# A segmented LSTM: places 0 to 7 projected once, two sets of gate banks four steps earlier, another form of the last comparison

### Which function is being tuned?

```python
def _L0_cond_ref(x, h0, Wx, Wh, b):
    N, T, D, H = (64, 128, 256, 256)
    Hdim = h0.shape[1]
    xW = jnp.einsum('ntd,dg->ntg', x, Wx) + b
    def step(carry, xw_t):
        prev_h, prev_c = carry
        a = xw_t + prev_h @ Wh
        i = jax.nn.sigmoid(a[:, :Hdim])
        f = jax.nn.sigmoid(a[:, Hdim:2 * Hdim])
        o = jax.nn.sigmoid(a[:, 2 * Hdim:3 * Hdim])
        g = jnp.tanh(a[:, 3 * Hdim:])
        next_c = f * prev_c + i * g
        next_h = o * jnp.tanh(next_c)
        return ((next_h, next_c), next_h)
    c0 = jnp.zeros_like(h0)
    _, hs = jax.lax.scan(step, (h0, c0), jnp.swapaxes(xW, 0, 1))
    return jnp.swapaxes(hs, 0, 1)
x = x + _L0_cond_ref(x, cond_1024, L0_cond_Wx, L0_cond_Wh, L0_cond_b)
return x
```

### Which lines change?

- Places 0 to 7 no longer get a coarse projection. Their full projection (hi, cross and lo products) is made first, in steps 2 to 7, eight products a step; then that of places 8 to 15, in steps 8 to 16. There are 96 such products instead of 112.
- The coarse steps 8 to 15 (places 0 to 7 of the second sweep) inject xw_hi, the high part in float32, through eye_scaled, instead of the f16 copy. In step 8 the o bank is injected between the gate matmuls of the step.
- The products of h0 with Wh's low part, which used to be part of each full tile, are made by themselves in step 17 and added to xw_lo in step 18. The eight f16 copies of the later coarse tiles are gone.
- For tiles that are complete before step 7, and from step 8 on, ScalarE cuts a tile one step after its last product and VectorE the step after that, as before; tiles complete in step 7 are cut by ScalarE in that step, and VectorE cuts the tiles of steps 6 and 7 at the end of step 8.
- Two sets of gate banks are used in turn from step 20, not from step 24.
- The comparison at the end is four operations of one kind (now - tolerance <= before, now + tolerance >= before, for c and h), counted in four matmuls of 128 columns, instead of difference, two bounds and their product, counted in one of 261. The output of place 13 is taken from the third sweep, so the last step makes none, and the last store is one fewer.
- VectorE casts x_hi and makes x_lo ahead of a coarse copy in steps 1 and 2, not behind it.

Hunks that only add constants, tensors or semaphores, and helpers that go with them, are cut.

```diff
...
@@ -98,14 +100,21 @@
 MAIN = steps_of(PLAN, 0, 0, False)
 REST = steps_of(GENERAL, len(MAIN), len(PLAN), True)
-ALL_FULL = next(s.t for s in MAIN if not s.coarse and s.place < HALF)
-for s in MAIN[ALL_FULL:]:
-    s.bank_set = (s.t - ALL_FULL) % 2
+FIRST_FINE = next(s.t for s in MAIN if not s.coarse)
+OPENS_FINE = next(s.t for s in MAIN if not s.coarse and s.place == 0)
+for s in MAIN[FIRST_FINE:]:
+    s.bank_set = (s.t - FIRST_FINE) % 2
+for s in MAIN:
+    s.projection = "full" if not s.coarse else "high" if s.sweep > 0 and s.place < HALF else "coarse"
+for s in REST:
+    s.projection = "full"
+HIGH_FROM = next(s.t for s in MAIN if s.projection == "high")
 LAST_SWEEP = len(PLAN) - 1
 MEET = PLAN[LAST_SWEEP][2] - 1
 MEETS = next(s for s in MAIN if s.sweep == LAST_SWEEP - 1 and s.place == MEET)
-for s in MAIN[MEETS.t + 1:]:
+for s in MAIN[MEETS.t:-1]:
     s.output = True
+MAIN[-1].output = False
 EXACT = [s for s in MAIN + REST if not s.fresh]
 for number, s in enumerate(EXACT):
     s.h_count = number + 1
@@ -116,8 +125,8 @@
     s.hat_needed = max([u.hat_count for u in HATS if u.place == s.place and u.sweep < s.sweep], default=0)
-FULL_FROM = {next(s.t for s in MAIN if not s.coarse): REGIONS,
-             next(s.t for s in MAIN if not s.coarse and s.place < HALF): 2 * REGIONS}
+
+FULL_FROM = {FIRST_FINE: 2 * REGIONS}
 WLO_PIECES = 8
 WLO_AT = 4
 W_PIECES = 2 * BLOCKS
@@ -125,14 +134,27 @@
-COARSE, FULL = ([(half, r, full) for half in (1, 0) for r in range(REGIONS)] for full in (False, True))
+COARSE = [(1, r, False) for r in range(REGIONS)]
+FULL = [(half, r, True) for half in (0, 1) for r in range(REGIONS)]
 TILES = COARSE + FULL
 NUMBER = [(FULL if full else COARSE).index((half, r, full)) + 1 for half, r, full in TILES]
-
-PRODUCTS = [(tile, kind, k) for tile in range(REGIONS, len(TILES)) for kind in (("hi", "lo", "cross") if TILES[tile][2] else ("hi",))
-            for k in range(BLOCKS)]
-STEP_PRODUCTS = [0,0]+[4]*4+[7]*9+[6]*5+[3]
+START = REGIONS
+
+
+def products(tile, *kinds):
+    return [(tile, kind, k) for kind in kinds for k in range(BLOCKS)]
+
+
+
+PRODUCTS = (products(START, "hi", "cross") + products(START + 1, "hi", "cross") + products(START + 2, "hi", "cross")
+            + products(START, "lo") + products(START + 1, "lo") + products(START + 2, "lo")
+            + [product for tile in range(START + 3, len(TILES)) for product in products(tile, "hi", "cross", "lo")])
+STEP_PRODUCTS = [0, 0] + [8] * 6 + [6] * 3 + [5] * 6
 assert sum(STEP_PRODUCTS) == len(PRODUCTS)
+LAST_OF_TILE = ("lo", BLOCKS - 1)
+AT_ONCE = HIGH_FROM - 1
+H0_REST_AT = len(STEP_PRODUCTS)
+H0_REST_TILE = len(TILES)
 def products_of(t):
@@ -140,12 +162,15 @@
     return PRODUCTS[before:before + STEP_PRODUCTS[t]] if t < len(STEP_PRODUCTS) else []
-def tiles_done(t, full):
-
-    return [tile for tile, kind, k in (products_of(t - 1) if t > 0 else [])
-            if TILES[tile][2] == full and k == BLOCKS - 1 and kind == ("cross" if full else "hi")]
-
-
+def tiles_done(t):
+
+    return [tile for tile, *which in products_of(t) if tuple(which) == LAST_OF_TILE]
+
+
+def tiles_to_cut(t):
+
+    late = tiles_done(t - 1) if t > 0 and t - 1 < AT_ONCE else []
+    return late + (tiles_done(t) if t == AT_ONCE else tiles_done(t - 1) if t > AT_ONCE + 1 else [])
@@ -155,11 +180,8 @@
 FIRST_PRODUCTS = [(0, tile) for tile in range(5)] + [(1, 0), (1, 1), (1, 2), (0, 5), (1, 3), (0, 6), (1, 4), (0, 7), (1, 5), (1, 6), (1, 7)]
-LATER_COARSE = [tile for tile in range(REGIONS, len(TILES)) if not TILES[tile][2]]
-for tile in LATER_COARSE:
-    COPIES["act" if NUMBER[tile] % 2 else "dve"].append((tile, WHOLE))
-COARSE_FROM = {1: (range(REGIONS), FEW), HALF // 2: (range(REGIONS), REST_OF_HALF), HALF: (LATER_COARSE, WHOLE)}
-STORES = ((14, 16), (0, 4), (4, 8), (8, 12), (12, 13), (13, 14))
+COARSE_FROM = {1: (range(REGIONS), FEW), HALF // 2: (range(REGIONS), REST_OF_HALF)}
+STORES = ((13, 16), (0, 4), (4, 8), (8, 12), (12, 13))
 GENERAL_STORES = ((0, 4), (4, 8), (8, 12), (12, 14), (14, 15), (15, 16))
...
@@ -343,7 +360,7 @@
             engine.wait_ge(s_verdict, 1)
             agreeing = engine.alloc_register("agreeing")
             engine.reg_load(agreeing, verdict[0:1, 0:1])
-            engine.br_lt(agreeing, P, on_true="general_" + name, on_false="agreed_" + name)
+            engine.br_lt(agreeing, VIEWS * P, on_true="general_" + name, on_false="agreed_" + name)
             nc.switch_bb("agreed_" + name, parent=opened[name])
...
@@ -482,10 +499,7 @@
                     if t == 2:
                         cut_coarse(3, REST_OF_HALF)
                         nc.scalar.activation(eye_scaled[:, :], eye_sb[:, :], ACT.Copy, scale=full_scale[:, 0:1]).then_inc(s_eye, 1)
-                    for tile in tiles_done(t, full=False):
-                        if (tile, WHOLE) in COPIES["act"]:
-                            cut_coarse(tile, WHOLE)
-                    for tile in tiles_done(t, full=True):
+                    for tile in tiles_to_cut(t):
                         cut_tile(tile)
             with general_path(act, "act"):
@@ -545,6 +559,18 @@
                 else:
                     coarse_copied(pe, (before,), WHOLE)
+            def h0_rest():
+
+                take_bank(H0_REST_TILE)
+                pe.wait_ge(s_wlo, WLO_PIECES)
+                to = tile_psum(H0_REST_TILE)[:, 0]
+                for r in range(REGIONS):
+                    for k in range(BLOCKS):
+                        for part in range(PARTS - 1):
+                            done = nc.tensor.matmul(to[:, r * ROWS:(r + 1) * ROWS], wh_lo[:, k, r], h0_parts[:, part, k * ROWS:(k + 1) * ROWS],
+                                                    start=(r == k == part == 0), stop=False, skip_group_check=True)
+                done.then_inc(s_h0_rest, 1)
+
             def high_product(tile, k):
                 half, r, full = TILES[tile]
                 pe.wait_ge(s_wxhi["dve"], k + 1)
@@ -553,15 +579,14 @@
                 pe.wait_ge(s_xhi[half][k], 1)
                 return product(tile_psum(tile), wx_hi, r, x_hi, half, k, start=(k == 0))
-            def initial(tile, parts_and_weights):
+            def initial(tile):
                 pe.wait_ge(s_h0, 2 + PARTS)
                 for k in range(BLOCKS):
-                    for parts, w in parts_and_weights:
-                        for part in range(parts):
-                            done = nc.tensor.matmul(tile_psum(tile)[:, 0, 0:ROWS], w[:, k, TILES[tile][1]],
-                                                    h0_parts[:, part, k * ROWS:(k + 1) * ROWS], start=False, stop=False,
-                                                    skip_group_check=True)
+                    for part in range(PARTS):
+                        done = nc.tensor.matmul(tile_psum(tile)[:, 0, 0:ROWS], wh_hi[:, k, TILES[tile][1]],
+                                                h0_parts[:, part, k * ROWS:(k + 1) * ROWS], start=False, stop=False,
+                                                skip_group_check=True)
                 return done
             def project(tile, kind, k):
@@ -578,39 +603,47 @@
                 else:
                     pe.wait_ge(s_wxlo, k + 1)
                     done = product(tile_psum(tile), wx_lo, r, x_hi, half, k)
-                if k == BLOCKS - 1 and kind == ("cross" if full else "hi"):
-                    if half == 0 and not full:
-                        done = initial(tile, ((1, wh_hi),))
-                    elif half == 0:
-                        pe.wait_ge(s_wlo, WLO_PIECES)
-                        done = initial(tile, ((PARTS, wh_hi), (PARTS - 1, wh_lo)))
-                    done.then_inc(s_tile if full else s_coarse_tile, 1)
+                if (kind, k) == LAST_OF_TILE:
+                    if half == 0:
+                        done = initial(tile)
+                    done.then_inc(s_tile, 1)
             IFG0, IFG1, O = range(GATE_BANKS)
+            def inject_bank(s, bank):
+
+                regions = (*R_IFG, R_O)[bank]
+                parts = {"coarse": ((eye_coarse, xw_coarse),), "high": ((eye_scaled, xw_hi),),
+                         "full": ((eye_scaled, xw_hi), (eye_scaled, xw_lo))}[s.projection]
+                if s.projection == "high" and s.t == HIGH_FROM:
+                    pe.wait_ge(s_eye, 1)
+                    pe.wait_ge(s_xwhi, NUMBER[START + regions[-1]])
+                last_user = s.t - 2 if FIRST_FINE + 2 <= s.t < len(MAIN) else s.t - 1
+                if s.t != FIRST_FINE + 1:
+                    pe.wait_ge(s_sig_o if regions is R_O else s_tanh_g[bank], last_user + 1)
+                for n, (eye_part, part) in enumerate(parts):
+                    nc.tensor.matmul(gate_psum(s, bank)[:, 0:len(regions) * COLS], eye_part[:, :],
+                                     part[:, s.place, regions[0]:regions[-1] + 1].rearrange("p r c -> p (r c)"),
+                                     start=(n == 0), stop=False, skip_group_check=True)
```

(102 more changed lines are left out.)

### What did one profiled run look like?

One profiled execution on the slowest core, in us unless ns is written; L12 is line 12 of the kernel. 1 busy time (PEld: TensorE's weight loads), 2 busy tenths in 40 slices (PEclk: granted clock), 3 DMA queues, 4 the chain that ended last, 5 costly groups with the idle time before them and its releaser, 6 DMA issues.

```text
span 158.7 us, 6276 instructions; the slowest of 8 cores (154.3 to 158.7 us)
## 1 busy us (share of the span) xinstructions
PE 145.0 (91%) x2450; PEld 121.5 (77%) x2450; DVE 111.8 (70%) x565; ACT 91.2 (57%) x434; POOL 16.9 (11%) x33
## 2 busy tenths in 40 slices
PE   6179978989999999999999999999999999999970
PEld 2024725658778777789889999999999999999960
DVE  1149497999899788775776676676577577686786
ACT  3030576867777867764746556566565555464450
POOL 6055130000000000000000000000002212212111
PEclk9956999999999999999999999999999999999998
DMA  3999200000000000000000000000000002010020
GB/s 61 262 174 286 46 0 6 2 0 4 0 4 2 0 4 0 4 2 4 0 6 4 0 4 4 0 6 6 0 4 21 22 0 71 6 65 8 4 84 17
DMA packets 2484, 4.74 MB, mean 30 GB/s; under 512 B 528, under 2 KB 1040, under 8 KB 2448
## 3 DMA queue, kind: packets, MB, share of 16 engines
q1 hardware_dynamic: 2448, 4.27, 10.9%
HBM read 3.22 MB, written 1.05 MB: 27 GB/s over the span
## 4 chain that ended last, share of the span: by engine, by line
PE 83%; DVE 9%; issue 5%; ACT 2%; DVEq 0%
PE psum L619 37%; PE psum L607 20%; PE psum L538 18%; PE psum L531 7%; DVE xw_coarse L725 2%; PE psum L562 1%; DVE prod L806 1%; DVE prod L801 1%; ACT sig_if L467 1%; ACT tanh_c L476 1%; DVE x_lo L730 1%; DVE c L811 1%; DVE h_hat L760 1%; DVE ones L718 0%; DVE apart L939 0%
## 5 line engine op out<-in xcount | busy, mean ns | idle before, releaser
L619 PE MATMUL psum<-h_hat,wh_hi 128*128 128x64 f16 x848 | 53.7, 193 | 1.0 <-DVE h_hat L760 1.0
L467 ACT ACTIVATE sig_if<-psum 128x128 f32<-128x128 f32 x106 | 29.8, 282 | 32.3 <-PE psum L619 32.0
L619 PEld LDWEIGHTS psum<-h_hat,wh_hi 128*128 128x128 f16 x848 | 39.0, 97 | 2.4 <-DVE h_hat L760 1.8
L619 PE MATMUL psum<-h_hat,wh_lo 128*128 128x64 f16 x544 | 40.1, 192 | 0.0
L801 DVE TENSOR_TENSOR prod<-sig_if,c 128x64 f32<-128x64 f32 x104 | 23.2, 223 | 22.7 <-ACT sig_if L467 22.7
L607 PE MATMUL psum<-xw_hi,eye_scaled 128*128 128x192 f32 (+1 forms) x102 | 32.9, 324 | 0.7 <-ACT tanh_g L469 0.7
L476 ACT ACTIVATE tanh_c<-c 128x64 f32<-128x64 f32 x104 | 21.0, 249 | 16.3 <-DVE c L811 16.3
L619 PEld LDWEIGHTS psum<-h_hat,wh_lo 128*128 128x128 f16 x544 | 29.3, 97 | 0.0
L607 PE MATMUL psum<-xw_lo,eye_scaled 128*128 128x192 f32 (+1 forms) x102 | 27.7, 273 | 0.0
L469 ACT ACTIVATE tanh_g<-psum 128x64 f32<-128x64 f32 x106 | 24.7, 233 | 0.0
L806 DVE TENSOR_TENSOR prod<-sig_if,tanh_g 128x64 f32<-128x64 f32 x106 | 23.1, 218 | 0.0
(11 more groups left out here) (84 smaller groups left out, 169.2 us busy)
## 6 DMA issues: line engine op xcount, KB each, us to landing
wx_raw<-Wx SPq DMA_DIRECT2D x2, 512.0 KB, 7.6
x_sb<-x SPq DMA_DIRECT2D x2, 512.0 KB, 8.4
wh_raw<-Wh SPq DMA_DIRECT2D x4, 256.0 KB, 9.6
y<-y_sb SPq DMA_DIRECT2D x3, 256.0 KB, 2.5
y<-y_sb SPq DMA_DIRECT2D x1, 128.0 KB, 1.9
y<-y_sb SPq DMA_DIRECT2D x2, 64.0 KB, 1.9
eye_sb<-eye SPq DMA_DIRECT2D x1, 64.0 KB, 8.3
bias_sb<-bias SPq DMA_DIRECT2D x1, 4.0 KB, 8.9
```

The source lines that it names most:

```text
L467: nc.scalar.activation(sig_if[:, m].rearrange("p f c -> p (f c)"), gate_psum(s, m)[:, 0:2 * COLS], ACT.Sigmoid, scale=unscale).then_inc(s_ ...
L619: done = nc.tensor.matmul(gate_psum(s, bank)[:, at * COLS:(at + 1) * COLS], weights[:, k, r], state[:, k, first:first + COLS], start=False ...
```

### How fast was the old version?

| | before |
|---|---|
| time, median of 3 runs | 160.37 us (160.31 to 160.46) |
| the profiled execution's own time | 160.47 us |
| span of its slowest core (core 1) | 158.7 us |
| spans of the 8 cores | 154.3 to 158.7 us |
| PE busy | 145.0 us (91% of the span) |
| DVE busy | 111.8 us (70%) |
| ACT busy | 91.2 us (57%) |
| granted TensorE clock, core 1, mean | 0.976 |
| chain that ended last | PE 83%, DVE 9%, issue 5%, ACT 2% |

### Faster or slower?

Slower: a run takes 1.5% more time than it did.

| | before | after |
|---|---|---|
| time | 160.36 us (160.31 to 160.46, 4 runs) | 162.78 us (162.08 to 163.33, 4 runs) |
| ratio after / before | | 1.0147 (95% interval 1.0105 to 1.0188) |
| spans of the 8 cores | 154.3 to 158.7 us | 157.0 to 161.2 us |
| PE busy, slowest core | 145.0 us | 146.9 us |

A forecast was written before the change was run, and what follows sets the result against it. Until step 20 TensorE (about 2.41 us a step) and VectorE (near 2.4) were taken to compete as bounds; +2.1 - 1.4 - 0.85 = -0.15 us gave 160.2 us, 8 times in 10 between 158.6 and 162.2.

The forecast's parts named there:

- work moved forward: Steps 1 to 19: eight products a step from step 2 and three new waits; step 20 begins +2.1 us later.
- two bank sets: The four steps from 20 to 24: 11.5 us become one of 2.9 and three of 2.41, -1.4 us.
- the end: Final comparison: two dependent VectorE operations fewer, none beside GpSimd's addition, reduction half as wide; about -0.85 us.
- the strongest way to the other side: Waits of steps 3, 5, 9 cost tenths more; TensorE, idle in steps 17 to 19, loses clock: 162.3 us; slower 0.36.
- The waits that it named: Step 3 for x_lo's second block, 4.1 us; step 5 for a bank, 4.0; step 9 after three cuts, 3.2 to 3.5.

### Why was the prediction wrong?

The prediction said 160.2 us, no change to speak of, by the sum +2.1 for work moved forward, -1.4 for two bank sets and -0.85 for the end. The kernel took 162.78 us against 160.36, ratio 1.0147 (1.0105 to 1.0188), and that is outside its range of 158.6 to 162.2 us. Two steps of it failed. The sum had no term for TensorE's granted clock, which cost 1.75 us, and its term for the work moved forward was 1.2 us too small (2.1 said, 3.3 measured).

**What made the kernel slower.** Moving the projection forward lets step 20 begin 3.3 us later, of which two waits of TensorE are 2.1 us; the two bank sets and the end give back 1.64 and 0.93 us; and the fall of the clock adds 1.75 us. Taking away the fall of the clock alone brought the ratio from 1.0147 to 1.0038, taking away the two waits alone to 1.0012, and both together to 0.9914. So neither is the whole cause: the waits are the larger cost, but they stood in the sum, and the clock is the largest part of what the prediction missed.

**The step that failed: the granted clock, left out of the sum.** Once the projection was made by step 16, TensorE had 1.72 us of work in the 2.14 us of step 17 and 1.36 us in those of step 18 (before, it was busy without a gap in steps 10 to 19). Behind that the granted clock fell to the lower of its two levels, 1.2 GHz instead of 2.4, just where steps 19 and 20 are full of TensorE work: on the slowest core step 20 took 4.61 us where the same step takes 2.55 us at the full clock. With 11 dummy matmuls in steps 17 to 19 and nothing else changed, the clock stayed at 1.00 on all eight cores through steps 17 to 22 and the ratio to the kernel before fell from 1.0147 to 1.0038: 0.0109 of 160.36 us, or 1.75 of the 2.4 us, uncertain by about 0.9 us. The windows say the same: without the filling steps 19 to 24 took 0.4 to 2.4 us more, by core. The prediction named this loss, together with a few tenths more on each wait, as the strongest way to the other side and put that at 162.3 us, but kept it out of the sum. Its condition was right in kind and not in size: it had TensorE idle for over half of steps 17 to 19, and the clock fell though it was idle for only 0.42 and 0.78 us of 2.14 in steps 17 and 18.

The Trainium skill bears on this, in "TensorE: Matmul & The Clock Gate". Part 1 says that "the default state is throttled, and activity releases the throttle", and that the phase of the gate is not tied to the kernel; "A second HAM failure mode: psum-queue depth-cycling" tells of short idle times between groups of matmuls, frequent enough to make the clock go back and forth between its levels. The trace agrees: on core 1 no idle time of steps 17 and 18 was longer than 0.56 us, the clock came back while TensorE was busy all the time, and in the same program it fell within step 18 on six cores, at the start of step 19 on one and in the middle of step 19 on one. Here it fell and came back once.

**The work moved forward: right in kind, too small by about 1.2 us.** With the clock kept by the dummy matmuls, the way from step 1 to step 20 is 50.6 us (28.30 + 19.84 + 2.45) against 47.3 before (core 1, 24.48 to 71.78 us), which is +3.3. The waits that it named came as told: 4.26 us for step 3, where TensorE waits for the second block of x's low part (4.1 predicted), 4.09 for step 5, where it waits for a bank (4.0), and 3.26 for step 9, behind three cuts of VectorE (3.2 to 3.5). The first two were worth 2.1 us net: with x_lo made one step earlier and two products moved out of step 5, steps 1 to 10 fell from 28.3 to 26.2 us and the ratio from 1.0147 to 1.0012.

What was mis-sized is the rest. Steps 4, 6 and 7 have eight products each and had no wait named for them. By the prediction's own figures such a step takes 2.65 us (2.41 for seven products, 0.24 for one more); they took 3.04, 2.89 and 3.34 us, 1.3 us more together. The chain of waits shows why for steps 4 and 7 (start us, us, what):

```profile
32.72 0.47 PE psum L652 x16
33.19 0.56 PE psum L552 x2
33.75 0.14 PE psum L587 x6
33.89 1.49 PE psum L552 x6
35.38 0.15 PE psum L587 x6
35.53 0.24 PE psum L625 x3
...
44.68 1.73 ACT xw_hi L466 x3
```

Step 4 waits for nothing: behind each of the two tiles that it completes stand six small matmuls of h0 (L587), 0.14 and 0.15 us, and the eight products take 2.05 us. In step 7 ScalarE cuts three tiles in a row, 1.73 us, before it can begin the sigmoid of step 8. Besides, steps 13 to 18 all take 2.14 us, where 2.1 was used. How the prediction had filled each step is not on record, so how the 1.2 us divide among these is open.

**Why 3.9 us less TensorE work gained nothing there.** Steps 2 to 9 got 60 products where they had 44; at 0.24 us each (1.70 us for seven) that is 3.9 us more, and with the waits steps 1 to 10 became 7.0 us longer. Steps 10 to 19 got 29 fewer, which is 7.0 us of TensorE work, but only shrank from 22.84 to 19.83 us: from step 13 on they lie at 2.14 us, where the chain through ScalarE and VectorE takes over. What was saved beyond that became idle time, and then lost the clock.

**Two bank sets from step 20: the term is right, slightly better.** Predicted -1.4 us for steps 20 to 24. At the full clock they take 9.95 us (12.40 less 2.45) against 11.59 before: -1.64. Not all of it is the bank sets: step 20 also has three products fewer, which is 0.7 us by 0.24 us each (an estimate), and it fell from 3.61 to 2.55 us where the prediction had 2.9; the three steps behind it fell from 7.98 to 7.40 us. No kernel with the second bank set alone was run. In the kernel as changed the slow clock ate this gain whole on the slowest core: steps 19 to 24 took 14.76 us there, and 14.70 before.

**The end: right.** Predicted -0.85 us; from the last step's first sigmoid to the end 5.25 us became 4.32, which is -0.93. The reduction fell from 0.42 to 0.28 us. The subtraction of h took 0.55 us beside GpSimd's addition; its successor, with no such addition beside it, takes 0.29 us. The kernel before has the same subtraction on c too, with GpSimd idle:

```profile
154.75 0.29 DVE L928 TENSOR_TENSOR apart<-c,c_met 128x128 f32<-128x128 f32 x1
...
155.72 0.45 POOL L388 TENSOR_TENSOR y_sb<-h_f,x_sb 128x128 f32<-128x128 f32 x1 [2.32 <-DVE h_f L755]
```

So the 0.26 us on top are the addition beside it, on core 1. On cores 5, 6 and 7 of the same execution it was the other way round: the subtraction took 0.28 us and GpSimd's addition 0.64. No kernel with the new end alone was run.

**The float32 injection costs nothing where the chain sets the step.** Steps 13 and 14 inject the float32 high part for the next step and steps 15 to 17 the f16 copy, and all take 2.14 us. For the fuller steps before them it was not measured apart.

The sum by measured terms: +3.3 - 1.64 - 0.93 = +0.7 us, which the kernel with its idle time filled shows (ratio 1.0038, +0.6 us), and with 1.75 us for the clock it is +2.5, against the +2.4 measured.

### What carries over to other kernels?

When a change takes work off the engine that bounds a stage, ask first what bounds the stage then; below that floor the savings become idle time. Where TensorE gets idle time just ahead of a stage that it bounds, put the clock into the sum as a term and not into the tail: here it was 1.75 us, more than any term of the change but one, and 11 dummy matmuls in the idle time, which lengthened no step, took it away. And when work is moved forward, list for each moved piece the last engine that feeds it or frees its bank, at the step where it now stands: two such waits cost 2.1 us here, and moving one instruction and two products cured them. Count with each piece also what goes along with it: six small matmuls of h0 behind each tile took 0.14 us.

### What did the runs show of the hardware that was not expected?

The granted clock fell although TensorE still worked 1.72 and 1.36 us in two steps of 2.14 us (core 1), and was never idle for longer than 0.56 us in them. The same kernel had kept the clock over idle times of 0.95 and 1.03 us in steps 3 and 5, with 24.83 us of work in the 28.30 us of steps 1 to 10, and the kernel before with 9.75 us of work in 11.2 (24.5 to 35.7 us). And the loss has a size that differs by core in one execution of one program: steps 19 to 24 took 12.84, 13.71, 14.11 and 14.76 us on cores 3, 6, 0 and 1, and 12.39 to 12.42 us on all eight with the idle time filled. At the end of the kernel before, a VectorE subtraction of two 128x128 float32 tensors took 0.29 us alone and 0.55 us beside a GpSimd addition on core 1, while on cores 5, 6 and 7 the subtraction took 0.28 us and the addition 0.64 instead of 0.45.
